# Output projection of a gated delta-rule layer in float16 halves, with reordered filler slots

### What is the reference?

```python
q, k, v, z = split(layernorm(x) @ W_qkvz)         # 8 heads of 128 each
q, k, v = silu(causal_conv4(q, k, v))
core = chunk_gated_delta_rule(q, k, v, g, beta)   # chunks of 64 tokens, state S
h = norm_weight * (core * rsqrt(mean(core * core, -1) + 1e-6))
h = h * silu(z)
y = h.reshape(B, T, 1024) @ W_out                 # the output projection, to 512 columns
x = x + layernorm(y)                              # eps 1e-5
x = x + layernorm(quantised_ffn(layernorm(x)))    # ternary weights, second stage
```

### What was edited?

- Setup: `wo` is scaled by the norm weight, divided by its largest absolute value (a maximum over all partitions), and split into a float16 high half and a float16 low half in the same memory. The scale that is left out of the product is put into the epsilon of the layer norm behind it (`y_eps0`).
- Per half tile: VectorE multiplies the bank by the gate twice, once into float16 (`hh[:, 0]`) and once into float32 (`hT`, now in the memory of `uc`), and then subtracts the one from the other into `hh[:, 1]`.
- The projection is 24 float16 products in place of 8 float32 ones (16 instructions): high x high and high x low for all heads, then low x high.
- Slots: the two transposes of `xT` are separate pieces and the gates join the piece behind them; `matrix` joins the piece behind it; on VectorE the statistics of x and some `more()` and `rest()` calls move.

```diff
--- before.py
+++ after.py
@@ -100,7 +100,7 @@
 
 PER_TILE = {
     "A_ready": 2, "unit_diagonal": 1, "L_ready": 5, "U0_ready": 1, "T0_ready": 1, "U_ready": 4,
-    "o_square": 2, "o_var": 4, "o_rstd": 2, "o_scale": 2, "o_norm": 2,
+    "o_square": 2, "o_var": 4, "o_rstd": 2, "o_scale": 2, "o_norm": 2, "h_high": 2, "h_low": 2,
     "y_stats": 2, "y_eps": 1, "y_rstd": 1, "x2_ready": 1,
     "f_stats": 2, "f_eps": 1, "f_rstd": 1, "f_norm": 1, "f_affine": 1, "f_max": 2,
 }
@@ -171,6 +171,10 @@
         w_half = sb("w_half", [P, 1])
         wba = sb("wba", [P, KC, 2 * H])
         wo = sb("wo", [P, H, C])
+        woh = wo[:, :, :].rearrange("p h n -> p (h n)").bitcast(F16).rearrange("p (h i n) -> p h i n", h=H, i=2)
+        wo_scale = sb("wo_scale", [P, 1])
+        wo_inv = sb("wo_inv", [P, 1])
+        y_eps0 = sb("y_eps0", [P, 1])
         cw = sb("cw", [P, NCONV, TAPS])
         cw_now = sb("cw_now", [P, NCONV])
         nw = sb("nw", [P, 1])
@@ -236,7 +240,8 @@
         orr = sb("orr", [P, NP])
         of = sb("of", [P, NP])
         on = o
-        hT = sb("hT", [P, H, P])
+        hh = sb("hh", [P, 2, H, P], F16)
+        hT = uc
         yst = sb("yst", [P, 6])
         ymv = sb("ymv", [P, 2])
         yve = sb("yve", [P, 1])
@@ -255,6 +260,7 @@
         w_scaled, w_high, w_low = sem("weights_scaled"), sem("weights_high"), sem("weights_low")
         w_low_pool = sem("weights_low_pool")
         w_reduced = sem("weights_reduced")
+        wo_staged, wo_reduced, wo_scaled, wo_high = (sem(f"output_weights_{x}") for x in ("staged", "reduced", "scaled", "high"))
         setup = {e: sem(f"setup_{e}") for e in ("dve", "act", "pool")}
         filled = [sem(f"bank{k}_filled") for k in range(8)]
         emptied = [sem(f"bank{k}_emptied") for k in range(8)]
@@ -307,6 +313,8 @@
         HALF = 2 * H * D
 
         qk_words = qk[:, :, :, :, :, :, :].rearrange("p s r b c i t -> p (s r b c i t)")
+
+        wo_stage = qk_words[:, 0:H * C].rearrange("p (h n) -> p h n", h=H)
 
         def split_columns(j):
             return wq[:, j // 2, j % 2 * HALF:(j % 2 + 1) * HALF].rearrange("p (h c) -> p h c", h=4)
@@ -489,7 +497,7 @@
                         for k in range(KC):
                             mm = pe.transpose(bank_of(name, t)[:, k * P:(k + 1) * P], xin[:, b, k * P:(k + 1) * P], ident)
                         fill(name, t, mm)
-                    yield
+                        yield
 
                     for b in range(B):
                         drained(pe, f"xT{b}", t)
@@ -690,12 +696,15 @@
                 normalised_output(n, 1)
                 yield
 
-                drained(pe, "hT1", n)
+                after_all(pe, "h_high", n)
                 until_free(pe, "y", n)
                 for h in range(H):
-                    mm = pe.matmul(bank[2][:, :], hT[:, h, :], wo[:, h, :], start=(h == 0), stop=(h == H - 1))
-                    if h == H // 2 - 1:
-                        yield
+                    for wi in range(2):
+                        pe.matmul(bank[2][:, :], hh[:, 0, h, :], woh[:, h, wi, :], start=(h + wi == 0), stop=False)
+                yield
+                after_all(pe, "h_low", n)
+                for h in range(H):
+                    mm = pe.matmul(bank[2][:, :], hh[:, 1, h, :], woh[:, h, 0, :], start=False, stop=(h == H - 1))
                 fill("y", n, mm)
                 yield
 
@@ -876,6 +885,8 @@
             for j in range(SPLITS):
                 act.wait_ge(w_scaled, j + 1)
                 act.activation(split_halves(j)[0], split_stage(j), ACT.Copy).then_inc(w_high, 1)
+            act.wait_ge(wo_scaled, 1)
+            act.activation(woh[:, :, 0, :], wo_stage, ACT.Copy).then_inc(wo_high, 1)
             act.wait_ge(setup["dve"], 7)
             tiles_of(front, main, lambda n, b: iter(()))
 
@@ -1019,9 +1030,9 @@
                                     yield
                                 if part == 1 and i in (1, 4):
                                     decay_exponents(i // 3)
+                    if i == 5 and part == 1 and t + 1 < TILES:
+                        x_statistics(t + 1)
                     if i == 7:
-                        if part == 1 and t + 1 < TILES:
-                            x_statistics(t + 1)
                         lengths(t, part)
                     if i >= 1:
                         silu_of(t, part, i - 1)
@@ -1105,9 +1116,12 @@
                 after_all(dve, "A_ready", n)
                 dve.tensor_tensor(at[:, :, :], at[:, :, :], unit_c.unsqueeze(1).broadcast_to([P, NU, CH]), ALU.max
                                   ).then_inc(s["unit_diagonal"], 1)
+                rest()
                 after(dve, "coef_ready", t, 7)
                 scaled("vT", 2, vs)
                 after_all(dve, "unit_diagonal", n)
+                if n > 0:
+                    after_all(dve, "h_low", n - 1)
                 dve.tensor_tensor(uc[:, :, :], at[:, :, :], level_mask(0), ALU.mult).then_inc(s["U0_ready"], 1)
                 after_all(dve, "U0_ready", n)
                 dve.transpose(tc_[:, :, :], uc[:, :, :]).then_inc(s["T0_ready"], 1)
@@ -1141,6 +1155,8 @@
                     empty(f"kS{c}", n, op)
                     if c == 1:
                         next(norm0)
+                        for _ in range(2 if b == 0 else 2):
+                            more()
                     more()
                     more()
                     if c == 1:
@@ -1168,8 +1184,9 @@
                         more()
                     if c == 0:
                         next(norm0)
-                        for _ in range(3):
+                        for _ in range(1):
                             more()
+                next(norm0)
                 for _ in other:
                     pass
 
@@ -1193,10 +1210,15 @@
                 for name in ("z1", "z3"):
                     drained(dve, name, n // 2)
                 until_filled(dve, f"hT{c}", n)
-                op = dve.tensor_tensor(hT[:, :, c * CH:(c + 1) * CH],
-                                       bank[2][:, :].rearrange("p (h t) -> p h t", h=H),
-                                       zg[:, par, :, b, c * CH:(c + 1) * CH], ALU.mult)
-                empty(f"hT{c}", n, op)
+                src = bank[2][:, :].rearrange("p (h t) -> p h t", h=H)
+                cols = slice(c * CH, (c + 1) * CH)
+                dve.tensor_tensor(hh[:, 0, :, cols], src, zg[:, par, :, b, cols], ALU.mult).then_inc(s["h_high"], 1)
+                empty(f"hT{c}", n, dve.tensor_tensor(hT[:, :, :], src, zg[:, par, :, b, cols], ALU.mult))
+                yield
+
+                after(dve, "h_high", n, c + 1)
+                drained(dve, f"hT{c}", n)
+                dve.tensor_tensor(hh[:, 1, :, cols], hT[:, :, :], hh[:, 0, :, cols], ALU.subtract).then_inc(s["h_low"], 1)
                 yield
 
             def tail(n, b):
@@ -1207,7 +1229,7 @@
                 after(dve, "y_stats", n, 1)
                 dve.bn_aggr(ymv[:, :], yst[:, :]).then_inc(s["y_stats"], 1)
                 after(dve, "y_stats", n, 2)
-                dve.tensor_scalar(yve[:, :], ymv[:, 1:2], LN_EPS, None, ALU.add).then_inc(s["y_eps"], 1)
+                dve.tensor_scalar(yve[:, :], ymv[:, 1:2], y_eps0[:, 0:1], None, ALU.add).then_inc(s["y_eps"], 1)
                 yield
                 after_all(dve, "y_rstd", n)
                 op = dve.tensor_scalar(yn[:, :], bank[2][:, :], ymv[:, 0:1], yr[:, 0:1], ALU.subtract, ALU.mult)
@@ -1276,8 +1298,23 @@
             dve.wait_ge(ld[2], 16 * 6)
 
             dve.tensor_scalar(cw_now[:, :], cw[:, :, HALO], w_scale[:, 0:1], None, ALU.mult)
-            dve.tensor_scalar(wo[:, :, :], wo[:, :, :], nw[:, 0:1], w_half[:, 0:1], ALU.mult, ALU.mult).then_inc(
-                setup["dve"], 1)
+            dve.wait_ge(w_low, SPLITS // 2)
+            dve.wait_ge(w_low_pool, SPLITS // 2)
+            dve.tensor_scalar(wo_stage, wo[:, :, :], nw[:, 0:1], None, ALU.mult).then_inc(wo_staged, 1)
+            dve.wait_ge(wo_staged, 1)
+            dve.tensor_reduce(wo_inv[:, :], wo_stage, AX.XY, ALU.max, apply_absolute_value=True).then_inc(wo_reduced, 1)
+            dve.wait_ge(setup["pool"], 4)
+            dve.tensor_scalar(wo_scale[:, :], wo_scale[:, :], 1e-30, None, ALU.max).then_inc(wo_reduced, 1)
+            dve.wait_ge(wo_reduced, 2)
+            dve.reciprocal(wo_inv[:, :], wo_scale[:, :]).then_inc(wo_reduced, 1)
+            dve.tensor_scalar(y_eps0[:, :], wo_scale[:, :], w_half[:, 0:1], 1e-30, ALU.mult, ALU.max).then_inc(wo_reduced, 1)
+            dve.wait_ge(wo_reduced, 4)
+            dve.tensor_scalar(wo_stage, wo_stage, wo_inv[:, 0:1], None, ALU.mult).then_inc(wo_scaled, 1)
+            dve.reciprocal(y_eps0[:, :], y_eps0[:, :]).then_inc(wo_reduced, 1)
+            dve.wait_ge(wo_reduced, 5)
+            dve.tensor_scalar(y_eps0[:, :], y_eps0[:, :], y_eps0[:, 0:1], LN_EPS, ALU.mult, ALU.mult)
+            dve.wait_ge(wo_high, 1)
```

(5 more changed lines are left out.)

### What does the profiler show before the change?

How to read it: one execution, slowest core, us unless ns; L and a number is a source line. 1 busy time by engine, 2 the same in 40 slices (tenths; PEclk the granted TensorE clock), 3 DMA queues, 4 the chain that set the end, 5 groups by cost and what they waited for, 6 DMA issues and landing times.

```text
span 4768.3 us, 130151 instructions
## 1 busy us (share of the span) xinstructions
PE 4150.8 (87%) x55424; PEld 3253.3 (68%) x55488; DVE 3535.7 (74%) x8266; ACT 2201.5 (46%) x5962; POOL 1085.7 (23%) x973
## 2 busy tenths in 40 slices
PE   1999999999899999999999999999998999998576
PEld 1777777777777777777777777777777777776443
DVE  4777787777777777777777877777777777776587
ACT  2554445444544454444444544444444444443254
POOL 1222222222222222222222222222222222222110
PEclk9999999999999999999999999999999999999788
DMA  3000000000000000000000000000000000000132
GB/s 111 6 15 15 11 15 11 15 13 13 15 15 13 13 15 11 15 11 15 15 13 12 15 11 15 11 15 15 15 11 15 11 15 11 15 11 19 49 133 106
DMA packets 54689, 104.94 MB, mean 22 GB/s; under 512 B 10720, under 2 KB 10720, under 8 KB 53600
## 3 DMA queue, kind: packets, MB, share of 16 engines
q1 hardware_dynamic: 54112, 96.61, 6.0%
HBM read 63.04 MB, written 33.55 MB: 20 GB/s over the span
## 4 chain that ended last, share of the span: by engine, by line
PE 61%; DVE 21%; ACT 11%; issue 6%; DMA 1%; POOL 0%; SPq 0%; DVEq 0%; ACTq 0%; POOLq 0%
PE bank L558 22%; PE bank L608 13%; PE bank L696 9%; DVE S L1155 5%; DVE cv L1013 4%; PE bank L596 3%; PE bank L639 3%; PE bank L666 2%; PE bank L652 2%; ACT cv L795 2%; PE bank L503 1%; DVE tc L1138 1%; DVE o L1163 1%; DVE zg L930 1%; ACT raw L790 1%
## 5 line engine op out<-in xcount | busy, mean ns | idle before, releaser
L558 PE MATMUL bank<-xnh,wq 128*128 128x256 f16 x12288 | 1547.2, 278 | 2.9 <-DVE zg L930 2.5
L1013 DVE SCALAR_TENSOR_TENSOR cv<-raw,cw,cv 128x256 f32<-128x256 f32 x2304 | 1105.9, 540 | 534.6 <-ACT border L798 533.0
L558 PEld LDWEIGHTS bank<-xnh,wq 128*128 128x128 f16 x12288 | 1150.1, 99 | 223.6 <-issue 49.0
L1427 POOL TENSOR_TENSOR lc<-at,cst 128x512 f32<-128x512 f32 x320 | 440.6, 1382 | 611.0 <-DVE at L1106 356.7
L1448 POOL TENSOR_TENSOR orr<-ov,half_neg 128x4 f32<-128x4 f32 x128 | 130.2, 1017 | 1712.4 <-DVE ov L1184 1712.4
L839 ACT ACTIVATE pc<-bank 128x512 f32<-128x512 f32 x320 | 193.7, 605 | 697.4 <-PE bank L608 696.8
L696 PE MATMUL bank<-wo,hT 128*128 128x512 f32 x1024 | 457.3, 600 | 3.7 <-DVE hT L1196 3.7
L608 PEld LDWEIGHTS bank<-tc,lc 64*64 64x64 f32 x10240 | 333.6, 137 | 146.9 <-issue 140.9
L608 PE MATMUL bank<-tc,lc 64*64 64x64 f32 x10240 | 375.6, 224 | 38.7 <-issue 28.9
L608 PE MATMUL bank<-pc,uc 64*64 64x64 f32 x8192 | 294.0, 221 | 110.5 <-issue 104.3
L608 PEld LDWEIGHTS bank<-pc,uc 64*64 64x64 f32 x8192 | 260.6, 134 | 172.7 <-issue 152.2
(11 more groups left out here) (170 smaller groups left out, 6544.7 us busy)
## 6 DMA issues: line engine op xcount, KB each, us to landing
xin<-in_L_attn_x SPq DMA_DIRECT2D x64, 256.0 KB, 2.6
xs<-in_L_attn_x SPq DMA_DIRECT2D x64, 256.0 KB, 2.6
x_after_attention<-xs SPq DMA_DIRECT2D x64, 256.0 KB, 2.0
wq<-x_after_attention SPq DMA_DIRECT2D x10, 1024.0 KB, 5.7
out<-wq SPq DMA_DIRECT2D x10, 1024.0 KB, 4.3
wq<-in_L_attn_W_qkvz SPq DMA_DIRECT2D x4, 2048.0 KB, 28.3
qk<-x_after_attention SPq DMA_DIRECT2D x6, 1024.0 KB, 5.7
out<-qk SPq DMA_DIRECT2D x6, 1024.0 KB, 4.3
```

The source lines that it names most:

```text
L558: mm = pe.matmul(bank_of(name, t)[:, j * B * P:(j + 1) * B * P], wqh[:, k, h, wi, sel * D:(sel + 1) * D], xnh[:, xi, k, :, :], start=(k == ...
L1013: dve.scalar_tensor_tensor(out=acc, in0=inp, scalar=cw[:, f + j, tap:tap + 1], in1=acc, op0=ALU.mult, op1=ALU.add).then_inc(s["conv_step"], 1)
L1427: pool.tensor_tensor(lc[:, lev % 2], at[:, :, :], level_mask(lev), ALU.mult).then_inc(s["L_ready"], 1)
```

### How long did it take before?

| | us |
|---|---|
| median of 3 runs | 4758.67 (4757.43 to 4758.68) |
| the profiled execution: its own time | 4770.05 |
| the profiled execution: span | 4768.3 |
| TensorE matmul busy | 4150.8 (87%) |
| VectorE busy | 3535.7 (74%) |
| ScalarE busy | 2201.5 (46%) |
| GpSimd busy | 1085.7 (23%) |

### What happened to the run time?

The edit saved 5.5% of the run time.

The changed kernel takes 4494.8 us (median of 4 runs, 4493.4 to 4500.4) against 4758.7 us before: a ratio of 0.9446, 95% interval 0.943 to 0.9462. That is 264 us less, six to seven times the forecast step, and outside the range on record (4665 to 4785 us).

A forecast was written before the change was run, and what follows sets the result against it. The prediction took TensorE as the bound where the change acts. It summed 4759 - 115 (projection) + 58 (VectorE) + 18 (setup), with merged slots at zero, to 4720 us, range 4665 to 4785 us.

The forecast's parts named there:

- the forecast step: Whole kernel: the predicted change in time, from 4759 us before to 4720 us after.
- the merged slots: TensorE's filler slots: filler work moves, two slots fewer at the end of every second tile; counted as zero.
- The projection's saving: Output projection on TensorE: 24 float16 products in 5.2 us against 7.03 us, saving 1.8 us a tile, 115 us in all.
- VectorE's price: Turn between tiles: VectorE's second product and subtraction add 2.6 us a tile, of which 0.9 us shows, 58 us in all.
- The setup: Ahead of TensorE's first product: added maximum, scaling, copy, subtraction and small steps cost 18 us.
- The strongest way to the other side: VectorE delays turn, level chain and taps by 2.6 us a tile, 166 us; 4828 us; slower by over 0.2%: 0.22.

### Why was the prediction wrong?

**The main cause.** The gain is the order of the filler slots, not the float16 projection. TensorE's reordered `yield`s and VectorE's moved calls alone, with a float32 projection, took 246 of the 264 us (4521.1 against 4766.6 us on one chip). TensorE was then busy 68 us less for the same work and idle 181 us less, so most of the gain is gaps that closed, and about a quarter is work that ran faster. The float16 projection alone took 25 us. Within the slots, giving the gate matrix its own slot again cost 131 us, and putting the transposes of x together and the gates apart again cost 95 us.

**The step that failed** is "I count them as zero, since they close one gap and open another". It is the prediction's term for the merged slots, and it had no price for either side. In the trace before, a slot with only the gate matrix offered some 1.2 us of work while the triangular inverse waited on VectorE's transpose and ScalarE's copies; gaps of 2.18 us and 1.39 us followed. The matrix merged with a piece of the input projection gives 2.6 us, and every later piece of that projection comes one or two slots earlier. ScalarE's wait for the projection's filled bank went from 541 to 248 us and VectorE's wait for ScalarE's copy of the border columns from 533 to 262 us. With only the gate matrix's slot put back they were 529 and 412 us, so this slot brings back nearly all of the first and about half of the second. New gaps did open, as said: TensorE's wait for VectorE's `tc` grew from 36 to 43 us, and one for its read of bank 2 (`sse`, 29 us) appeared. They are far smaller than those closed: the three that nearly vanished fell by 162 us together.

**The clock was left out.** In the trace before, TensorE ran at a granted clock of 0.68 for 5.3 us in which it never paused, right behind a gap of 1.95 us in the turn; scores that need 1.97 us took 3.27 us. Scores that took over 2.3 us stood only behind that gap, in 22 of the 32 pairs of tiles, and in none of the changed kernel. The test is the changed kernel with the old order of transposes and gates put back: it took 4597.5 us, with such scores in 29 pairs. With that gap filled by unused transposes it took 4508.0 us on another chip, 88 us less by the ratios to the kernel before, although TensorE then does 60 us of unused work, and no scores were slow. The stretch behind the gap showed 1.00 in place of 0.68, and useful busy time fell by 91 us. Against the changed kernel, the one with the old order of transposes and gates is 77 us more busy for the same work and 23 us more idle. So about three quarters of what that order gave was the clock. For the gate matrix's slot it is the smaller part: 28 us more busy time and 107 us more idle time in the kernel with only that put back. The Trainium skill says in "TensorE: Matmul & The Clock Gate", section "What's actually happening", that an idle TensorE is gated down to 1.2 GHz; 0.68 is a mean between that level and 2.4 GHz, and the runs agree.

**The projection's saving was right in its mechanism and a little too large.** A float16 product of 512 columns was forecast at 0.218 us and took 0.216 us. From its start to the next instruction the projection went from 6.96 to 5.27 us, 108 us over 64 tiles, and its busy time fell by 100 us, where 115 us was forecast. The forecast had taken the row's 7.03 us, which reaches 0.07 us into the next instruction.

**VectorE's price was right too, and slightly low.** Forecast for its second product and the subtraction were 0.9 us a tile in the turn, 58 us in all. Without the second product and the subtraction the kernel was 65 us faster, 1.0 us a tile. One sees it in the turn: the state update waits behind both products, and the normalisation of x, and with it TensorE's transposes of x, behind the subtraction. Timeline of VectorE after:

```profile
2322.12 0.69 DVE L1215 TENSOR_TENSOR hh<-bank,zg 128x512 f16<-128x512 f32 x1 [0.32 <-PE bank L692]
2322.72 0.68 DVE L1216 TENSOR_TENSOR uc<-bank,zg 128x512 f32<-128x512 f32 x1
2323.32 2.15 DVE L1171 SCALAR_TENSOR_TENSOR S<-S,ex,bank 128x128 f32<-128x128 f32 x8
...
2325.98 0.69 DVE L1221 TENSOR_TENSOR hh<-uc,hh 128x512 f16<-128x512 f32 x1
2326.59 1.00 DVE L972 TENSOR_SCALAR xin<-xin,xmv,xr 128x512 f32<-128x512 f32 x2
2327.50 1.28 DVE L1093 TENSOR_TENSOR kdec<-bank,coef 128x512 f32<-128x512 f32 x2
```

**The setup was right.** 18 us was forecast; TensorE's first product came at 117.55 us in place of 99.79 us, 17.8 us.

The forecast of 4720 us, 39 us under the kernel before, was near for the float16 projection by itself (25 us measured); the terms as measured, 108 us less 65 and 18, give the same 25 us, though the 65 us were taken with the new order of slots. The strongest way to the other side, VectorE's 2.6 us a tile all on the path and a time of 4828 us, did not come: 1.0 us of it was.

**What stays open.** The two parts of the slots put back one at a time give 131 + 95 = 226 us. The other 20 us of the 246 can be VectorE's moved calls or an interaction; no run split them. The two parts do not add up in busy time either (28 + 77 us against the 68 us that all slots together gave), so they are not independent. Nor was the gate matrix's slot tried with a filler, so whether the earlier pieces or the longer slot closes its gaps isn't told apart.

### What carries over to other kernels?

A change of order can be worth more than the arithmetic it comes with: list each slot's length beside the wait it has to cover, and look at what the slot order does to the lead of one engine's pieces over the next one's. When TensorE is the bound, price a gap by the granted clock behind it too: look for the same instruction with two durations. Where no useful work can fill a gap, unused work may pay, as it did here.

### What did the runs show of the hardware?

Behind a gap of 1.95 us the granted clock was 0.68 over the next 5.3 us of unbroken work. Four transposes stood ahead of the gap, and ahead of them mostly 0.7 to 1.0 us of idle time in the kernel with the old order of transposes and gates, and 0.40 us in the kernel before. The scores behind the gap ran slow in 29 of 32 pairs of tiles in the one and in 22 in the other. With 16 transposes in the gap the clock stayed at 1.00, and none ran slow. The unused work, 59.8 us, shortened the kernel by 88 us, more than the 30 to 60 us expected.

The same gaps don't always cost the same. In the kernel with the old order of transposes and gates the products that update the state also ran slow at times behind gaps of 1.28 and 0.91 us (2.08 us for 16). In the changed kernel they took 1.16 us behind gaps of the same length. Timelines of TensorE, in that order:

```profile
2369.43 1.09 PE L659 MATMUL bank<-tc,uc 64*64 64x128 f32 x16 [1.28 <-DVE tc L1153]
2371.43 0.92 PE L693 MATMUL bank<-cst,o 128*128 128x128 f32 x4 [0.91 <-DVE sse L963]
2372.28 2.08 PE L673 MATMUL bank<-pc,kdec 64*128 64x128 f32 x16
```

```profile
2319.35 1.09 PE L658 MATMUL bank<-tc,uc 64*64 64x128 f32 x16 [1.28 <-DVE tc L1152]
2321.35 0.63 PE L692 MATMUL bank<-cst,o 128*128 128x128 f32 x4 [0.91 <-DVE sse L962]
2321.91 1.16 PE L672 MATMUL bank<-pc,kdec 64*128 64x128 f32 x16
```

Filling the one gap took the slow stretches at the other away as well (these products are busy 166.2 us in that kernel and 152.5 us with the filler), so the gaps of a tile pair must not be priced one by one.
